# Lead products paced at five per two blocks, token sums in two column strips, bias products on separate rows

**Trace summary.** How to read it: one execution, slowest core, us unless ns; L and a number is a source line. 1 busy time by engine, 2 the same in 40 slices (tenths; PEclk the granted TensorE clock), 3 DMA queues, 4 the chain that set the end, 5 groups by cost and what they waited for, 6 DMA issues and landing times.

```text
span 131.4 us, 2230 instructions; the slowest of 8 cores (130.8 to 131.4 us)
## 1 busy us (share of the span) xinstructions
PE 116.4 (89%) x732; PEld 64.8 (49%) x732; DVE 108.7 (83%) x185; ACT 82.5 (63%) x176; POOL 103.7 (79%) x77
## 2 busy tenths in 40 slices
PE   6779998899989899985599956999999999999990
PEld 6434854434454235422155324599698787434430
DVE  5119987799869999999999999998892289999942
ACT  3138484998865988999684694869991145450000
POOL 5899999989999999999999999999992026650000
PEclk9999999999999999999999999999999999999999
DMA  3999810568888663989731796000000000000004
GB/s 115 193 251 284 341 65 10 160 109 211 276 232 212 228 102 65 267 219 324 207 49 36 195 319 210 2 0 0 5 0 0 0 2 5 0 0 0 0 4 155
DMA packets 5775, 15.94 MB, mean 121 GB/s; under 512 B 586, under 2 KB 1514, under 8 KB 5124
## 3 DMA queue, kind: packets, MB, share of 16 engines
q1 hardware_dynamic: 5764, 15.80, 43.2%
HBM read 11.05 MB, written 0.56 MB: 88 GB/s over the span
## 4 chain that ended last, share of the span: by engine, by line
PE 57%; DVE 21%; issue 8%; ACT 7%; DMA 4%; SPq 1%; DVEq 1%; ACTq 0%
PE ps L1353 12%; PE ps L1303 11%; PE ps L1191 8%; DVE lead L945 7%; PE ps L1134 5%; PE ps L1249 4%; DMA home<-in_ctxT 4%; DVE home L965 4%; DVE ps L965 4%; PE ps L1209 3%; PE ps L1154 3%; ACT ps L780 3%; ACT ps L795 2%; DVE home L971 2%; PE ps L1220 2%
## 5 line engine op out<-in xcount | busy, mean ns | idle before, releaser
L1191 PE MATMUL ps<-diag_a,suffix 128*128 128x512 f32 x64 | 33.6, 626 | 2.7 <-DVE lead L945 1.9
L795 ACT ACTIVATE ps<-dd_own,home 128x255 f32<-128x255 f32 x64 | 27.9, 468 | 3.8 <-DVE home L965 2.1
L669 POOL TENSOR_TENSOR home<-dd_own,b_own 128x1024 f32<-128x1024 f32 x12 | 28.0, 2371 | 0.6 <-DMA dd_own<-dd 0.6
L965 DVE TENSOR_TENSOR_SCAN home<-ps,home 128x512 f32<-128x512 f32 x20 | 24.1, 1214 | 0.0
L677 POOL TENSOR_TENSOR home<-home,c_own 128x1024 f32<-128x1024 f32 x10 | 23.5, 2362 | 0.0
L780 ACT ACTIVATE ps<-ps 128x512 f32<-128x512 f32 x32 | 18.3, 574 | 8.2 <-PE ps L1191 8.2
L945 DVE TENSOR_TENSOR lead<-ps,du_t 128x512 f32<-128x512 f32 x32 | 21.4, 678 | 0.8 <-ACT ps L780 0.6
L1303 PE MATMUL ps<-x,w_down 128*128 128x256 f32 x72 | 17.8, 387 | 0.9 <-DVE lead L945 0.7
L1191 PEld LDWEIGHTS ps<-diag_a,suffix 128*128 128x128 f32 x64 | 10.1, 189 | 13.1 <-issue 12.4
L1353 PE MATMUL ps<-w_up,diag_a 128*128 128x512 f32 x36 | 16.0, 594 | 0.0
L1303 PEld LDWEIGHTS ps<-x,w_down 128*128 128x128 f32 x72 | 13.0, 190 | 3.6 <-issue 2.2
(11 more groups left out here) (139 smaller groups left out, 173.7 us busy)
## 6 DMA issues: line engine op xcount, KB each, us to landing
dd_own<-dd SPq DMA_DIRECT2D x16, 256.0 KB, 5.2
w_down<-in_down_w SPq DMA_DIRECT2D x2, 1152.0 KB, 10.7
home<-in_down_rows SPq DMA_DIRECT2D x1, 2048.0 KB, 8.7
w_up<-in_up_w SPq DMA_DIRECT2D x1, 1280.0 KB
z<-in_xz SPq DMA_DIRECT2D x1, 1024.0 KB, 11.1
w_up<-in_up_w SPq DMA_DIRECT2D x1, 1024.0 KB
home<-in_ctxT SPq DMA_DIRECT2D x2, 256.0 KB, 4.2
x<-in_xT SPq DMA_DIRECT2D x1, 512.0 KB, 8.0
```

Of the source, the lines that this page charges most:

```text
L669: nc.gpsimd.tensor_tensor(block_states(j).rearrange("p (s l) -> p s l", l=HALF), dd_own[:, j % DD_RING, 1, None, :].broadcast_to([P, OWN, ...
L795: nc.scalar.activation(decay_bank(h)[:, k * HALF + 1:(k + 1) * HALF], dd_own[:, j % DD_RING, 0, 1:HALF], ACT.Exp, scale=a_own[:, j, s:s + ...
L965: nc.vector.tensor_tensor_scan(to, decay_bank(h), half_states(h), 0.0, ALU.mult, ALU.add).then_inc(scanned, 1)
L1191: nc.tensor.matmul(ps[:, bank, :], suffix[:, c, t * P:(t + 1) * P], diag_a[:, c, g * GROUP:(g + 1) * GROUP, :].rearrange("p n e -> p (n e) ...
```

**Starting point.**

| what | value |
|---|---|
| median of 3 runs | 133.35 us (133.13 to 133.48) |
| the profiled execution's own time | 133.15 us |
| its span, slowest of 8 cores (range of cores) | 131.4 us (130.8 to 131.4) |
| PE (TensorE matmul) busy | 116.4 us, 89% |
| DVE (VectorE) busy | 108.7 us, 83% |
| POOL (GpSimd) busy | 103.7 us, 79% |
| ACT (ScalarE) busy | 82.5 us, 63% |
| granted TensorE clock, lowest and highest of the cores | 0.998 and 1.000 |
| chain that ended last, by engine | PE 57%, DVE 21%, issue 8%, ACT 7%, DMA 4% |

**Computes.**

```python
# 1: x (4, 512, 512), ctx (4, 512, 256), state size 16, inner width 512
xp = in_proj_w @ ctx;  u = silu(causal_conv4(xp) + conv_b)
dt_lo, B, C = split(x_proj_w @ u)
delta = softplus(dt_proj_w @ dt_lo + dt_proj_b);  A = -exp(A_log)
state = state * exp(delta * A) + (delta * u) * B      # over 512 steps
y = (sum_n state * C + D * u) * silu(layernorm(x))
x = x + tanh(g_xattn) * y
# 2: t = layernorm(x)
logits = t @ gate_w.T;  two best experts, softmax over the two -> combine (T, 8)
h_e = gelu(t @ wd_e.T + bd_e)                         # bottleneck of 128, exact gelu
out = sum_e combine_e * (h_e @ wu_e.T + bu_e) + gelu(t @ ws_d.T + bs_d) @ ws_u.T + bs_u
x = x + tanh(g_ffn) * out
```

**Patch.** VectorE's `multiply` steps are spread over the blocks at five per two blocks (the last falls in block 8 and not in block 10), and in block 0 they come behind the start states. The token sums are turned round: the moving operand is the 256 tokens of x (or of its squares), the sums for logits and mean go to partitions 0 to 63 and the sums of squares to partitions 64 to 127 of one PSUM bank; `turn_tokens` brings them back to one token per partition. The sums of chunk 2 move behind the last fold, whose wait and products are split in two, and one `down` product moves there too. `spread` multiplies a broadcast column by the identity, so VectorE's two diagonal matrices go. The transposes of the combine weights come at the 12th `up` product, and the two bias products use 32 rows each, 0 to 31 and 32 to 63, ahead of the shared expert's `up` products, where before each followed its product and used all 128 rows.

```diff
-AHEAD = 11
-CATCH_UP = 3
+UNITS_IN_TWO_BLOCKS = 5
-DOWN_BEFORE_STATES = 6
-SHARED_LATE = 2
+DOWN_BEFORE_STATES = 5
 def units_until(j):
-    if j == 0:
-        return FIRST_UNITS
-    return min(len(LEADS), AHEAD + 2 * j - max(0, CATCH_UP - j))
+    return min(len(LEADS), FIRST_UNITS + (UNITS_IN_TWO_BLOCKS * j + 1) // 2)
...
-        yield from (("multiply", i) for i in range(first, middle))
         if j == 0:
             yield "start", 0
             yield "clear", 2
+        yield from (("multiply", i) for i in range(first, middle))
...
     yield from (("down", (e, 2)) for e in range(0, DOWN_BEFORE_STATES))
-    yield from (("down", (NX, c)) for c in range(2, SHARED_LATE))
+    yield "fold_first", NW - 1
+    yield "fold_last", NW - 1
     yield "tokens", 2
     yield "squares", 2
-    yield "fold", NW - 1
-    yield "turn", 0
-    yield "turn", 1
-    yield "turn", 2
-    yield from (("down", (NX, c)) for c in range(SHARED_LATE, NW))
-    yield "tokens", 3
-    yield from (("down", (e, 2)) for e in range(DOWN_BEFORE_STATES, 6))
-    yield "squares", 3
-    yield from (("down", (e, 2)) for e in range(6, 8))
-    yield from (("down", (e, 3)) for e in range(0, 1))
+    yield from (("turn", c) for c in range(NW - 1))
+    yield from (("down", (NX, c)) for c in range(2, NW))
+    yield "tokens", NW - 1
+    yield "squares", NW - 1
+    yield "turn", NW - 1
+    yield "down", (DOWN_BEFORE_STATES, 2)
+    yield "turn_tokens", 0
+    yield from (("down", (e, 2)) for e in range(DOWN_BEFORE_STATES + 1, 8))
     yield "spread", 0
-    yield "turn", 3
-    yield from (("down", (e, 3)) for e in range(1, 3))
+    yield from (("down", (e, 3)) for e in range(0, 2))
     yield "spread", 1
-    yield from (("down", (e, 3)) for e in range(3, 8))
+    yield from (("down", (e, 3)) for e in range(2, 8))
...
+COMB_TURNED_AT = 11
...
-            sp.dma_start(b_up[0:NE, :], up_b).then_inc(up_loaded, DMA)
+            for t in range(TT):
+                sp.dma_start(b_up[t * BLOCK:t * BLOCK + NE, :], up_b).then_inc(up_loaded, DMA)
...
             keep_residual(0)
-            keep_residual(1)
             act.wait_ge(norm_spread, 2)
             nc.scalar.activation(rstd[:], ps[:, SPREAD_BANK, HALF:2 * HALF], ACT.Copy).then_inc(rstd_ready, 1)
+            keep_residual(1)
...
             dve.wait_ge(tokens_done, 1)
-            step(nc.vector.tensor_copy(tokens[:], sums[:, :, 0:NX + 1]))
+            nc.vector.tensor_copy(token_rows[:], ps[:, TOKEN_BANK, HALF:2 * HALF]).then_inc(token_rows_ready, 1)
+            dve.wait_ge(tokens_turned, 1)
+            step(nc.vector.tensor_copy(tokens[:], by_token[:, :, 0:P // 2 + 1]))
...
-            norm(nc.vector.tensor_tensor(diag_t[:, 0], ident[:, None, :].broadcast_to([P, TT, P]), mean_t.broadcast_to([P, TT, P]), ALU.mult))
...
-            dve.wait_ge(rstd_raised, 1)
-            norm(nc.vector.tensor_tensor(diag_t[:, 1], ident[:, None, :].broadcast_to([P, TT, P]), rstd_t.broadcast_to([P, TT, P]), ALU.mult))
...
-            def sum_blocks(c):
+            def sum_blocks(c, first, end):
...
-                for s in range(OWN):
+                for s in range(first, end):
...
-                nc.tensor.matmul(ps[:, SPREAD_BANK, k * HALF:(k + 1) * HALF], ones[:, 0:P], diag_t[:, k].rearrange("p t e -> p (t e)"),
-                                 start=True, stop=True).then_inc(norm_spread, 1)
+                for t in range(TT):
+                    by_token = tokens[:, t, NX:NX + 1] if k == 0 else token_norm[:, 1, t:t + 1]
+                    last = nc.tensor.matmul(ps[:, SPREAD_BANK, k * HALF + t * P:k * HALF + (t + 1) * P], by_token.broadcast_to([P, P]),
+                                            ident[:], start=True, stop=True)
...
-                for t in range(TT):
-                    at = HALF + t * (NX + 2)
-                    last = nc.tensor.matmul(ps[:, TOKEN_BANK, at:at + NX + 1], x2[:, c, t * P:(t + 1) * P], token_w[:, c, :],
-                                            start=False, stop=False)
+                nc.tensor.matmul(ps[0:P // 2, TOKEN_BANK, HALF:2 * HALF], token_w[:, c, :], x2[:, c, :], start=False, stop=c == NW - 1)
...
-                for t in range(TT):
-                    at = HALF + t * (NX + 2) + NX + 1
-                    last = nc.tensor.matmul(ps[:, TOKEN_BANK, at:at + 1], squares[:, c, t * P:(t + 1) * P], one_of_dm, start=False,
-                                            stop=c == NW - 1 and t == TT - 1)
+                last = nc.tensor.matmul(ps[P // 2:P, TOKEN_BANK, HALF:2 * HALF], one_of_dm.broadcast_to([P, P // 2]), squares[:, c, :],
+                                        start=False, stop=c == NW - 1)
...
+            def turn_tokens():
+                pe.wait_ge(token_rows_ready, 1)
+                for t in range(TT):
+                    last = nc.tensor.transpose(ps[:, SPREAD_BANK, t * P:(t + 1) * P], token_rows[:, t * P:(t + 1) * P], ident[:])
+                last.then_inc(tokens_turned, 1)
...
-                if (e, t) == (NX, 0):
+                if n == COMB_TURNED_AT:
...
+                if (e, t) == (NX, 0):
+                    pe.wait_ge(comb_t_ready, 1)
+                    pe.wait_ge(summed, n + TT - len(UP_BANKS))
+                    for k in range(TT):
+                        rows = slice(k * BLOCK, (k + 1) * BLOCK)
+                        nc.tensor.matmul(ps[:, UP_BANKS[(n + k) % len(UP_BANKS)], :], comb_t[rows, k * P:(k + 1) * P], b_up[rows, :],
+                                         start=True, stop=False)
                 pe.wait_ge(gelu_done, e + 1)
-                o = ps[:, bank, :]
-                last = nc.tensor.matmul(o, h[:, e, tile], w_up[:, e, :], start=True, stop=e < NX)
-                if e == NX:
-                    pe.wait_ge(comb_t_ready, 1)
-                    last = nc.tensor.matmul(o, comb_t[:, tile], b_up[:], start=False, stop=True)
-                last.then_inc(up_done, 1)
+                nc.tensor.matmul(ps[:, bank, :], h[:, e, t * P:(t + 1) * P], w_up[:, e, :], start=e < NX, stop=True).then_inc(up_done, 1)
```

More of the change, by code:

```diff
@@ L410, in mamba_moe_kernel @@
         minus_rows = sb("minus_rows", [P, NE])
-        token_w = sb("token_w", [P, NW, NX + 1])
+        token_w = sb("token_w", [P, NW, P // 2])
+        token_rows = sb("token_rows", [P, HALF])
         kept_mean = sb("kept_mean", [P, TT])
         means = sb("means", [P, HALF + NX])
-        tokens = sb("tokens", [P, TT, NX + 1])
+        tokens = sb("tokens", [P, TT, P // 2 + 1])
         token_norm = sb("token_norm", [P, 3, TT])
-        diag_t = sb("diag_t", [P, 2, TT, P])
         shift, rstd = dd[:, 0, 0, 0], dd[:, 0, 0, 1]
@@ L431, in mamba_moe_kernel @@
         share = sb("share", [P, 5, TT, 1])
-        comb = sb("comb", [P, TT, P])
+        comb = sb("comb", [P, TT * (P + BLOCK)])
+        comb_by_tile = comb.rearrange("p (t e) -> p t e", t=TT)
         comb_t = suffix[:, 0, :]
@@ L468, in mamba_moe_kernel @@
         tokens_done = sem("tokens_done")
+        tokens_turned = sem("tokens_turned")
         down_done = sem("down_done")
@@ L512, in mamba_moe_kernel @@
         x_centred = sem("x_centred")
+        token_rows_ready = sem("token_rows_ready")
         means_ready = sem("means_ready")
@@ L526, in mamba_moe_kernel @@
         block = ctx.enter_context(nc.Block())
-        N_DT, N_DOWN, N_UP = 2, 2, 3
+        N_DT, N_DOWN, N_UP = 2, 2, 4
         DT_BIAS_ROW = P // 2
         DVE_MEMSETS = 5
-        DVE_CONSTS = DVE_MEMSETS + 1
+        DVE_CONSTS = DVE_MEMSETS + 2
         POOL_CONSTS = 12 + NX
         CENTRED, ROUTE_GAP, ROUTE_STEPS = 2, 11, 20
-        NORM_VAR, NORM_MEAN, NORM_STEPS = 2, 3, 4
+        TOKENS_KEPT, NORM_VAR = 1, 2
         @block.sync
@@ L618, in _ @@
             link(nc.gpsimd.memset(comb[:], 0.0))
-            link(nc.gpsimd.memset(comb[:, :, NX:NE], 1.0))
+            link(nc.gpsimd.memset(comb_by_tile[:, :, NX:NE], 1.0))
             assert made[0] == POOL_CONSTS, made
@@ L875, in _ @@
             nc.vector.memset(token_w[:, :, NX:NX + 1], 1.0 / DM).then_inc(dve_consts, 1)
+            nc.vector.memset(token_w[:, :, NX + 1:], 0.0).then_inc(dve_consts, 1)
             for c, d in CONV_ORDER:
@@ L1045, in first_of_best @@
                 step(nc.vector.tensor_tensor(to[:], work[:], over(found[:, k + 1]), ALU.is_equal))
-            sums = ps[:, TOKEN_BANK, HALF:HALF + TT * (NX + 2)].rearrange("p (t x) -> p t x", x=NX + 2)
+            by_token = ps[:, SPREAD_BANK, 0:HALF].rearrange("p (t x) -> p t x", x=P)
             logits, mean_t = tokens[:, :, 0:NX], tokens[:, :, NX:NX + 1]
@@ L1055, in _ @@
             settle_norm()
-            norm(nc.vector.scalar_tensor_tensor(square_t, sums[:, :, NX + 1:NX + 2], EPS, square_t, ALU.add, ALU.subtract))
+            norm(nc.vector.scalar_tensor_tensor(square_t, tokens[:, :, P // 2:P // 2 + 1], EPS, square_t, ALU.add, ALU.subtract))
             assert norms[0] == NORM_VAR
```

(44 more changed lines are left out.)

**Effect.** Slower: a run takes 7.4% more time than it did.

The changed kernel took 144.37 us (median of 5 runs, 142.21 to 145.58) against 133.35 us (133.04 to 133.91): ratio 1.0739, interval [1.0695, 1.0783], so 7% slower. The ratio compares only executions that count as fast (142.21 and 144.14 us for this kernel); the two medians alone would give 1.083. In every execution the mean granted TensorE clock was lowered on all eight cores (0.914 to 0.975), and on which of them most varied; no execution of this kernel shows a core at full clock throughout.

A forecast was written before the change was run, and what follows sets the result against it. TensorE's own work was taken to set the end, with GpSimd's last weighing (99.42 us) as floor before the last fold; -1.2 + 0.6 - 0.8 = -1.4 us gave 131.95 us, range 131.3 to 132.8 us.

The forecast's parts named there:

- The step that failed: Lead products' new pace: moves VectorE work forward without making less, GpSimd finishes no sooner, so it was given nothing.
- The floor ahead of the last fold: Last chunk's states, weighed by GpSimd until 99.42 us: of 1.8 us taken away ahead, only about 1.2 us gets through.
- Two terms behind the fold: Work moved behind the last fold, +0.6 us, and bias products at the end, -0.8 us.
- A pair of column strips: Behind the last fold: two pairs of strips at about 0.5 us replace 0.78 us of token sums and squares.
- the 0.25 us that the forecast let fill stalls: Behind the last fold: of +0.85 us added work, some 0.25 us fills present stalls, leaving +0.6.
- the bias products on separate rows: At the end: products costing 0.86 + 0.87 us are expected to overlap on separate rows, -0.8 us.
- The strongest counter-case: Neither strips nor row groups overlap and TensorE waits 0.5 us for token copies: about 134.0 us; slower given 0.04.

The follow-up runs named there:

- both of TensorE's steps moved: Changed kernel with first skip and fold behind the last argument, last sum of leads ahead of the first down products: 136.73 us against 133.30 us, inconclusive as a time.

**Why the prediction was wrong.**

The forecast was 131.95 us, a gain of 1.4 us; the changed kernel took 144.37 us against 133.35 us (ratio 1.0739, interval [1.0695, 1.0783]). The main cause is the new pace of the lead products: alone in the kernel before it cost 8% (ratio 1.0814).

- **The step that failed** is the one that gave the lead products' new pace a price of nothing, since it moves VectorE work forward without making less of it and GpSimd does not finish sooner. The sum of work was right (VectorE 109.3 us busy after, 108.7 us before), but work that moves on one engine changes what it waits for on others. With the pace alone put into the kernel before (five products per two blocks, and in block 0 behind the start states), it took 147.68 us against 135.76 us on that chip, ratio 1.0814 [1.0716, 1.0911]; with all of the change but the pace 134.63 us against the same 135.76 us, ratio 0.9922 [0.9894, 0.9949]. So the pace makes the whole loss, and the rest of the change, taken together, gains a little. What the order in block 0 contributes by itself was not separated.
- **How the pace costs: two waits of VectorE.** On the least disturbed core VectorE waited 3.26 us for the 29th lead product, since TensorE, which works in a fixed order, has the skip (the product for D * u) and the first fold ahead of that product's `arg`, and 4.14 us for decays (the factors exp(delta * A) of its own steps) behind the last sum of leads, since ScalarE copies that sum before it goes on with the decays, and TensorE has four down products ahead of that sum which wait for the first gate. Together 7.4 us; VectorE's last weighing ended 7.3 us later (106.54 against 99.26 us), and the last fold, which the forecast put at 99.5 us, started at 106.40 us. With the first fold moved behind the last `arg` the first wait was gone and the changed kernel took 139.92 us against 135.76 us, ratio 1.0301 [1.0239, 1.0363]. The rows of the kernel before had the sizes (fold 1.86 us, scan 1.2 us); the prediction never laid TensorE's order beside VectorE's new one.
- **How the pace costs: TensorE's clock.** Taking the last lead products early leaves TensorE idle ahead of the first gate, 4.67 us on that core, and the granted clock then stood at 0.50 (1.2 GHz): four down products took 3.75 us. So the 4.14 us wait is in part the clock's work. With dummy products, which nothing reads, in this stretch and in two shorter ones at 60 to 64 us, and the order unchanged, the mean clocks of the profiled execution were 0.984 to 0.999 and not 0.914 to 0.975, the same down products took 1.97 us, the wait for the decays 1.92 us, and the ratio fell from 1.0739 to 1.0406 [1.0329, 1.0482] (139.17 us against 133.30 us). The Trainium skill, page "TensorE: Matmul & The Clock Gate", Part 1 ("What's actually happening"), says that the array's clock is gated to 1.2 GHz when idle and that activity releases it. The traces agree: between 57 and 90 us each fall of the clock came behind waits of TensorE, and behind the stretches filled with dummies it held on all eight cores of the profiled execution. The waits alone do not tell where it falls, as behind some of the same length it held.
- **Waits and clock feed each other.** On the slowest core the clock had fallen at 64 us, the fold took 3.64 us and not 1.9 us, and VectorE's first wait was 5.58 us and not 3.26 us. On three other cores the clock fell behind TensorE's wait of 1.9 us ahead of the skip, and that wait of VectorE was 4.89 us. The cores spread from 137.5 to 142.6 us where they had spread from 130.8 to 131.4 us; the two at 142.4 and 142.6 us are those where it fell at 64 us and stayed low until about 77 us.
- **The floor ahead of the last fold was right.** The forecast had TensorE wait for GpSimd's last weighing, expected at 99.42 us, and gain 1.2 us. With the pace as before, the fold started within 0.2 us of that weighing's end; the median start over the cores was 99.1 us where it had been 100.2 us, a gain of 1.1 us.
- **Two terms behind the fold were mis-sized.** From the fold to the first up product +0.6 us was forecast; it was +0.94 us in the changed kernel (10.93 against 9.99 us) and +1.0 us without the pace (99.20 to 110.20 us). A pair of column strips took 0.58 us and not 0.5 us; and the 0.25 us that the forecast let fill stalls had no stall to fill, as the chain of the kernel before ran on TensorE without a break from the fold to its end. For the bias products on separate rows -0.8 us was forecast; the stretch from the first up product to TensorE's end became 0.51 us shorter: the pair took 1.06 us, and the two up products behind it 1.93 us, where two took 1.72 us. The kernel without the pace gained 1.1 us (134.63 against 135.76 us) and not 1.4 us.
- **The strongest counter-case named was the wrong one**: strips and rows that do not overlap, 134.0 us. They overlap in part and gain. The order of the engines and the clock, by which the time did go the other way, were not among the ways considered.

What stays open: whether the new pace is of use at all in an order made for it. With both of TensorE's steps moved, an undisturbed core took 130.3 us, but the clock still fell on other cores (134.8 us). With dummies too, the clock held in the profiled execution (in one of four it fell to 0.94 on two cores), and VectorE waited up to 2.4 us for a load that the moved fold had delayed (134.87 us against 133.31 us, ratio 1.0128 [1.0085, 1.0172]). How much of the 130.3 us is the pace and how much the rest of the change was not separated; VectorE was done on that core at 98.74 us, no earlier than on the cores of the kernel before (98.58 to 99.26 us), so no gain of the pace shows there. It is open as well why the clock falls on one core and not on the next behind the same waits.

**What to carry to other kernels.**

When steps of one engine are put into another order, list for each moved step what it waits for and who waits for it, and lay the fixed orders of all engines side by side around it: equal work is no argument. A step taken earlier leaves a hole where it was; if that hole is TensorE's, look at the granted clock of the stretch behind it, because the half clock turns a wait of one engine into a longer wait of the next (here 4.14 us of VectorE, and 1.92 us with the hole filled). A change in several parts needs a price, or a run, for each part: here a part of -1.1 us (134.63 against 135.76 us) was hidden behind one of +11.9 us (147.68 us).

**What the runs showed of the hardware.**

- The half clock followed short waits of TensorE on some cores and not on others, with the same program: with both of TensorE's steps moved, waits of 0.98 and 1.51 us at 61 to 65 us were followed by a clock of 0.50 on core 4 of one execution (134.8 us) and not on core 1 (clock 1.000, 130.3 us). With only the first fold moved, a wait of 2.17 us was followed by it on six cores and not on two. And in the profiled execution of the kernel before all eight cores had waits as long, and kept a clock of 1.00 there (core 0's timeline):

```profile
61.23 0.64 PE L1209 MATMUL ps<-lead,b_t 128*32 128x128 f32 x16 [1.58 <-DVE lead L945]
...
64.02 1.10 PE L1191 MATMUL ps<-diag_a,suffix 128*128 128x512 f32 x2 [1.09 <-DVE lead L945]
```

  So the length of a wait alone does not decide. The Trainium skill, page "TensorE: Matmul & The Clock Gate", Part 1 ("What's actually happening"), has the monitor look in windows that run free of the kernel's start, which would make such a spread between cores; no run here tested it.
- Products added to a kernel made it faster: with 28 dummies of 128 columns the ratio was 1.0406 and not 1.0739, 3.1% less time.
- One chip had a third level of the clock: with all of the change but the pace, and with TensorE busy without a break, core 0 was granted 0.81 between 115 and 120 us, in a kernel whose clock had been 1.00 until then. The row, with PE busy first and the clock third from last:

```profile
115.00:120.00 5.00, 5.00 (x11) 2.12 (x11) 5.00 (x8) 1.35 (x3) 1.18 (x2) 0.81 0.00 0
```

  The kernel before took 135.76 us on that chip and 133.3 us on others. The Trainium skill, page "TensorE: Matmul & The Clock Gate", section "Seeing it yourself", tells of a peak-current limit of 13/16 of the clock when three or more cores of a die run dense products; 13/16 is 0.81, and this row agrees, while on another chip the eight cores of the kernel before were granted 0.998 to 1.000 over their whole spans.
- Two float32 products in different column strips, or on different rows, do not run at the price of one: 0.58 us for two of 256 columns (one takes 0.43 us), 1.06 us for two of 512 (one takes 0.86 us).
